# Layer norms and the seed of the query/key norm by two-source vector instructions, in a one-core ViT block

## The chip, the cores and the metric

The kernel runs on one core of one Trainium2 chip, in one launch. The metric is the device time of that core in microseconds (us), the median of several runs. TensorE multiplies matrices, VectorE, ScalarE and GpSimd do elementwise work, and SyncE issues the DMAs; all of them run side by side and wait for each other through semaphores. "Arena" in the profile is the kernel's one large allocation of on-chip memory (SBUF), "bank" one of the eight banks of PSUM, where TensorE writes.

## The reference, cut to what matters

The input is 64 images of 3 x 224 x 224. Each becomes 196 tokens of 192 channels, then passes one attention layer of 12 heads and one mixture-of-experts layer.

```python
# patches: the image plus its four shifts by half a patch, cut in 16 x 16 patches
t = (t - mu) * rsqrt(var + EPS) * gamma + beta
h = einsum('bnp,dp->bnd', t, W) + b                # 64 x 196 x 192
x = (h - mean(h)) / sqrt(var(h) + 1e-5)            # layer norm 1
q, k, v = x @ qkv_weight.T
q = (q - mean) / sqrt(var + EPS) * SCALE           # per head of 16 channels
k = (k - mean) / sqrt(var + EPS)
h = h + softmax(q k^T) v @ proj_weight.T
x = (h - mean(h)) / sqrt(var(h) + 1e-5)            # layer norm 2
h = h + gate * expert(x)                           # the one best of 3 experts an image
```

## The kernel before, in words

The program has two phases. The first goes over the 64 images and does patches, norms, attention and the gate's sums; the second goes over them again and does the expert products. Every engine has its own hand-written instruction order: a `step` function is called for each image (`over_images`: four steps written out, a loop of four images a turn, eight steps written out), and within one step the engine works on several images at different stages. In step n VectorE normalises the queries and keys of image n+1, the tokens of image n+2 (layer norm 1) and the result of image n-1 (layer norm 2). GpSimd adds the shifted images of image n+5 in three large additions (`add_rows` L495, `add_cols` L505, `add_own` L513), folds the squares of image n+3 (`sum_squares`, L540, L542, L544), and takes the inverse roots of all token norms (`inverse_root`: an addition at L523 and a power at L525).

196 tokens are held as two halves of 98 rows, so a norm of a 98 x 2 x 192 tile takes two instructions. `norm_stats` (L854, L860) finds mean and variance on VectorE, GpSimd makes the inverse root, and `norm_apply` (L863 to L869; the instruction is recorded as L867) subtracts the mean and multiplies by the root, both of them pointer operands of one value a row. It is called by `norm_tokens` (tile `y`, read by TensorE's `turn_y`, L1266) and by `norm_h1` (tile `y2`). Behind the first call in VectorE's order stands the residual (L980) with the statistics of its result; behind the second stands `norm_attn` (L963, L967), and then the next step's `sum_qk` (L908).

`norm_qk` takes the inverse root of 98 x 48 sums by Newton steps. Its first instruction (L917) makes the seed from the bits of the sum, read as an integer: -0.5 times it plus a constant. Between the Newton instructions (L923, L925, L929) stand six pieces of `low_x` (L845, 128 x 196 elements each), which belong to the patches of a later image. Then come the products L935, `low_y2` (L995), the token statistics (L875, L877, L879, the first of which waits for TensorE's L1258), `low_qk` (L944), `tokens` (L888) and the statistics of layer norm 1.

On GpSimd one step reads: the two roots for image n+2, `add_rows`, the root for image n-1, `add_cols`, `sum_squares`, `add_own`. None of its additions waits for one of the two norms' results; the roots wait for VectorE's statistics.

Of the kernel before, what the change touches and what calls it, by code (L numbers as in the profile page):

```python
# [7 lines left out]
I32 = mybir.dt.int32  # L8
ALU = mybir.AluOpType
# [8 lines left out]
D = 192  # L18
HEADS = 12
# [48 lines left out]
def wait(engine, sem, count):  # L68

    if not isinstance(count, int) or count > 0:  # L70
        engine.wait_ge(sem, count)


def build_vit(nc, own, opposite, tokW, tokGamma, tokBeta, tokB, qkvW, projW, gateW, W1, b1, W2, b2, out):
# [4 lines left out]
    T = G // 2  # L79
# [6 lines left out]
    with ExitStack() as ctx:  # L86
        def sem(name):
            return ctx.enter_context(nc.semaphore(name))
# [5 lines left out]
        def take(parts, *dims, dt=F32):  # L94

            n = 1
            for x in dims:
                n *= x
            words = n if dt in (F32, I32) else (n + 1) // 2
            words = (words + 7) // 8 * 8  # L100
            at = used[0]
            used[0] += words
            assert used[0] <= WORDS, used[0]
            v = arena[0:parts, at:at + (n if dt in (F32, I32) else n // 2)]
            if dt != F32:
                v = v.bitcast(dt)
            if len(dims) > 1:
                names = [f"d{k}" for k in range(len(dims))]
                v = v.rearrange("p (" + " ".join(names) + ") -> p " + " ".join(names), **dict(zip(names, dims)))
            return v  # L110
# [33 lines left out]
        tok_sh, sh1, sh2 = take(T, 2), take(T, 2), take(T, 2)  # L144
        qk_var = take(T, 4 * HEADS)
        qk_t = take(T, 4 * HEADS)
        h0 = [take(T, 2, D) for _ in range(4)]
        y = take(T, 2, D)
        yT = take(KC, 2, NKC * G, dt=F16)
# [4 lines left out]
        qk_rs = take(T, 4 * HEADS)  # L154
# [100 lines left out]
        qk_step = [sem(f"qk_step{n}") for n in range(3 * NEWTON + 1)]  # L255
# [214 lines left out]
        def _(pool):  # L470
# [3 lines left out]
            pool.memset(eps_tok, EPS * (S_X * S_W) ** 2)  # L474
            pool.memset(minus_half, -0.5)
            pool.memset(qk_sq, EPS_QK)
            pool.memset(ident, 0.0).then_inc(const_ready, 1)
            pool.memset(ident16, 0.0).then_inc(const_ready, 1)
            pool.wait_ge(const_ready, 2)
# [318 lines left out]
        def _(dve):  # L798
# [40 lines left out]
            def low_x(im, d, c=None):  # L839

                s = im.slot(d, 4)
                if not c:
                    wait(dve, x_high, im.upto(d))
                cs = slice(0, CB) if c is None else slice(c, c + 1)
                last = dve.scalar_tensor_tensor(x_halves[s][:, 1, cs], xcat[im.slot(d)][:, cs], S_X,  # L845
                                                x_halves[s][:, 0, cs], ALU.mult, ALU.subtract)
                if c is None or c == CB - 1:
                    last.then_inc(x_split, 1)
# [14 lines left out]
            def norm_apply(src, dst, mv, rstd, steps, dst_ready, im, d):  # L863

                wait(dve, steps[2], im.upto(d))
                for j in range(2):
                    last = dve.tensor_scalar(dst[:, j], src[:, j], mv[:, j, 0:1], rstd[:, j:j + 1],  # L867
                                             ALU.subtract, ALU.mult)
                last.then_inc(dst_ready, 1)  # L869

            def token_stats(im, d):
# [23 lines left out]
            def norm_tokens(im, d):  # L895

                wait(dve, yT_ready, im.upto(d - 1))
                norm_apply(h0[im.slot(d, 4)], y, mv1, rstd1, ln1_stat, y_ready, im, d)
# [12 lines left out]
            def norm_qk(im, d, ahead=False):  # L911


                wait(dve, qk_summed[0], im.upto(d))
                wait(dve, qk_summed[1], im.upto(d))

                dve.tensor_scalar(qk_rs.bitcast(I32), qk_var.bitcast(I32), -0.5, float(0x5F3759DF),  # L917
                                  ALU.mult, ALU.add).then_inc(qk_step[0], 1)
                for n in range(NEWTON):
                    if ahead:  # L920
                        low_x(im, 3, 2 * n)
                    wait(dve, qk_step[3 * n + 0], im.upto(d))
                    dve.scalar_tensor_tensor(qk_t, qk_rs, -0.5, qk_rs, ALU.mult, ALU.mult).then_inc(qk_step[3 * n + 1], 1)  # L923
                    wait(dve, qk_step[3 * n + 1], im.upto(d))
                    dve.tensor_tensor(qk_t, qk_t, qk_var, ALU.mult).then_inc(qk_step[3 * n + 2], 1)  # L925
                    if ahead:
                        low_x(im, 3, 2 * n + 1)
                    wait(dve, qk_step[3 * n + 2], im.upto(d))
                    dve.scalar_tensor_tensor(qk_rs, qk_t, 1.5, qk_rs, ALU.add, ALU.mult).then_inc(qk_step[3 * n + 3], 1)  # L929
                wait(dve, qk_step[3 * NEWTON], im.upto(d))  # L930

                wait(dve, qk_high[1], im.upto(d - 1))
                for j in range(2):
                    rs = qk_rs[:, j * 2 * HEADS:(j + 1) * 2 * HEADS].rearrange("p (a h) -> p a h", a=2)
                    last = dve.tensor_tensor(  # L935
                        qk_n[:, :, j * HEADS:(j + 1) * HEADS, :],
                        (Y, Z)[j][0:T, 0:2 * D].rearrange("p (a h e) -> p a h e", a=2, e=HD),
                        rs.unsqueeze(3).to_broadcast([T, 2, HEADS, HD]), ALU.mult)
                last.then_inc(qk_normed, 1)
# [47 lines left out]
            def norm_h1(im):  # L987

                wait(dve, y2T_ready, im.upto(-2))
                norm_apply(h1[im.slot(-1)], y2, mv2, rstd2, ln2_stat, y2_ready, im, -1)  # L990
# [53 lines left out]
            sum_qk(zero, 0, 0)  # L1044
            sum_qk(zero, 0, 1)
            norm_qk(zero, 0)
            low_x(zero, 1)
            low_qk(zero, 0, 0)
# [11 lines left out]
            def step(im, patches, prepare, project, finish):  # L1060
                if prepare:
                    sum_qk(im, 1, 0)
                    sum_qk(im, 1, 1)
                    norm_qk(im, 1, im.has(3))
# [39 lines left out]
            last = Image(dve, B, 0)  # L1104
# [451 lines left out]
```

## Time and profile before

| | |
|---|---|
| three runs | 1915.23, 1917.71, 1919.89 us (median 1917.71) |
| span of the profiled execution | 1910.4 us |
| TensorE, VectorE, ScalarE, GpSimd busy | 1693.9, 1613.5, 1087.9, 849.9 us |
| granted clock of TensorE, mean | 0.826 |
| the chain of waits, by engine | TensorE 38%, VectorE 34%, issue 18%, GpSimd 8% |
| images in the first phase | 64, the last L867 at 1541 us |

The profiled execution's own span is 1910.4 us, from its first to its last instruction; the runs' median lies 7.3 us above it. The profile gives for each instruction when it started and how long it took; an instruction that has started and is held up inside counts as busy. So a long duration can be work or waiting, and the same instruction's shortest duration tells them apart. A line "x2" of the timeline is two instructions in a row, with the time from the start of the first to the end of the last. The engines are PE (TensorE), PEld (its weight loads), DVE (VectorE), ACT (ScalarE) and POOL (GpSimd).

### The profile page before, as it was taken

To read this page: it belongs to the slowest core of one execution; us is meant where nothing else is said; L and a number is where in the kernel's file an instruction comes from. 1 tells how busy PE (TensorE), PEld (TensorE's weight loads), DVE (VectorE), ACT (ScalarE), POOL (GpSimd) and SP (SyncE) were. 2 spreads that over 40 slices of the span, in tenths; PEclk is the share of its full clock that TensorE was granted. 3 is DMA by queue.
4 is the path that set the end of the run, shared out by engine and by line. 5 is a ranking of instruction groups with operands and counts; after the bars stand their busy time and mean duration, and the time that the engine had idled before them with its cause. 6 is when DMAs were issued, how large, how long until landed. Compare 5 with 4: busy or idle time off the path is not lost.

```text
span 1910.4 us, 47365 instructions
## 1 busy us (share of the span) xinstructions
PE 1693.9 (89%) x16416; PEld 1329.8 (70%) x16416; DVE 1613.5 (84%) x3756; ACT 1087.9 (57%) x2313; POOL 849.9 (44%) x785
## 2 busy tenths in 40 slices
PE   3699898988899889899889998889898879999999
PEld 3466666666666666666666666666666569999999
DVE  6688988888888898888988888988888557777777
ACT  1456656656655555555656665565557535555554
POOL 6755555555555555555555555555552100000000
PEclk7677888787877787877887778787779579999999
DMA  4312222222222222222222222222211123323322
GB/s 136 122 66 70 81 72 83 71 71 69 69 69 69 72 69 69 69 69 69 75 88 72 72 69 69 69 72 69 70 43 49 48 57 88 88 83 89 86 84 80
DMA packets 75713, 142.41 MB, mean 75 GB/s; under 512 B 10471, under 2 KB 58537, under 8 KB 75627
## 3 DMA queue, kind: packets, MB, share of 16 engines
q1 hardware_dynamic: 75660, 141.72, 23.3%
q8 instruction: 31, 0.51, 0.1%
q14 instruction: 22, 0.18, 0.0%
HBM read 109.57 MB, written 32.11 MB: 74 GB/s over the span
## 4 chain that ended last, share of the span: by engine, by line
PE 38%; DVE 34%; issue 18%; POOL 8%; ACT 1%; DMA 0%; DVEq 0%; POOLq 0%; SPq 0%; ACTq 0%
PE bank L1484 10%; PE bank L1224 10%; PE bank L1233 9%; POOL arena L525 5%; DVE arena L845 5%; DVE arena L867 4%; PE bank L1318 3%; DVE arena L935 3%; DVE arena L908 3%; DVE arena L854 3%; POOL arena L523 2%; DVE arena L888 2%; DVE arena L925 2%; PE bank L1351 2%; PE bank L1340 2%
## 5 line engine op out<-in xcount | busy, mean ns | idle before, releaser
L1224 PE MATMUL bank<-arena 128*98 128x193 f16 (+2 forms) x4608 | 658.4, 309 | 32.2 <-DVE arena L902 14.9
L1224 PEld LDWEIGHTS bank<-arena 96*98 96x98 f16 (+1 forms) x4608 | 526.0, 149 | 157.1 <-issue 35.6
L867 DVE TENSOR_SCALAR arena<-arena 98x192 f32<-98x192 f32 x256 | 433.5, 1733 | 65.3 <-POOL arena L525 65.3
L659 ACT ACTIVATE arena<-bank 98x392 f32<-98x392 f32 x768 | 364.2, 499 | 162.2 <-PE bank L1318 154.9
L523 POOL TENSOR_TENSOR arena<-arena 98x2 f32<-98x2 f32 x192 | 56.3, 293 | 652.5 <-DVE arena L879 344.0
L1318 PE MATMUL bank<-arena 64*98 64x196 f16 x1536 | 247.9, 301 | 1.6 <-ACT arena L659 1.4
L1484 PE MATMUL bank<-arena 128*98 128x192 f16 x2304 | 221.1, 246 | 0.0
L1484 PEld LDWEIGHTS bank<-arena 128*98 128x98 f16 x2304 | 198.8, 124 | 0.0
L1233 PE MATMUL bank<-arena 128*128 128x196 f16 (+1 forms) x1920 | 195.9, 249 | 2.8 <-DMA arena<-y_scratch 2.8
L1318 PEld LDWEIGHTS bank<-arena 64*98 64x98 f16 x1536 | 109.0, 137 | 123.1 <-issue 86.9
L495 POOL TENSOR_TENSOR arena<-arena 128x1260 f32<-128x1260 f32 x64 | 183.7, 2870 | 6.1 <-DMA arena<-in_own 6.1
L1340 PE MATMUL bank<-arena 98*32 98x196 f32 x3072 | 183.9, 361 | 0.6 <-ACT arena L659 0.6
L1266 PE MATMUL bank<-arena 98*96 98x98 f32 x512 | 83.6, 297 | 111.2 <-DVE arena L867 82.6
L513 POOL TENSOR_TENSOR arena<-arena 128x1176 f32<-128x1176 f32 x64 | 171.3, 2677 | 0.3
L1233 PEld LDWEIGHTS bank<-arena 128*128 128x128 f16 (+1 forms) x1920 | 166.6, 98 | 3.2 <-issue 3.0
L634 ACT ACTIVATE arena<-arena 98x768 f16<-98x768 f32 x128 | 101.1, 838 | 105.6 <-DVE arena L935 105.6
L786 ACT ACTIVATE arena<-arena 128x392 f16<-128x392 f32 x192 | 101.8, 530 | 103.7 <-PE bank L1484 103.7
L1266 PEld LDWEIGHTS bank<-arena 98*96 98x96 f32 x512 | 53.0, 147 | 134.7 <-DVE arena L867 91.7
L625 ACT ACTIVATE arena<-bank 98x384 f32<-98x384 f32 x128 | 62.8, 490 | 142.7 <-PE bank L1224 141.5
L1174 DVE SCALAR_TENSOR_TENSOR arena<-arena 128x392 f16<-128x392 f32 x192 | 103.0, 563 | 48.1 <-ACT arena L786 48.1
L525 POOL TENSOR_TENSOR arena<-arena 98x2 f32<-98x2 f32 x192 | 135.5, 706 | 15.0
L505 POOL TENSOR_TENSOR arena<-arena 128x1176 f32<-128x1176 f32 x64 | 137.3, 2145 | 0.3
(107 smaller groups left out, 2494.8 us busy)
## 6 DMA issues: line engine op xcount, KB each, us to landing
arena<-in_opposite SPq DMA_DIRECT2D x64, 675.0 KB, 4.0
arena<-in_own SPq DMA_DIRECT2D x64, 588.0 KB, 5.0
h_scratch<-arena SPq DMA_DIRECT2D x64, 147.0 KB
arena<-h_scratch SPq DMA_DIRECT2D x64, 147.0 KB
out<-arena SPq DMA_DIRECT2D x64, 147.0 KB
y_scratch<-arena SPq DMA_DIRECT2D x128, 49.0 KB, 1.9
y_scratch<-arena SPq DMA_DIRECT2D x64, 98.0 KB, 2.1
arena<-y_scratch SPq DMA_DIRECT2D x64, 98.0 KB, 2.4
```

The costliest lines, as they stand in the source:

```text
L495: pool.tensor_tensor(row_sum, opp_x[s][:, :, 0:SIDE, :], opp_x[s][:, :, 1:OPP, :], ALU.add).then_inc(rows_added, 1)
L505: pool.tensor_tensor(xcat[s].rearrange("p c (r q) -> p (c r) q", q=SIDE), rows[:, :, 0:SIDE], rows[:, :, 1:OPP], ALU.add).then_inc(cols_ad ...
L513: pool.tensor_tensor(flat, flat, own_x[s], ALU.add).then_inc(xcat_ready, 1)
L525: pool.tensor_tensor(dst, shifted, minus_half, ALU.pow).then_inc(done, 1)
L659: act.activation(prob[h], S[h % 2][0:T, 0:2 * G], ACT.Exp, scale=HD ** 0.5 / (S_QK * S_QK)).then_inc(prob_ready[h], 1)
L867: last = dve.tensor_scalar(dst[:, j], src[:, j], mv[:, j, 0:1], rstd[:, j:j + 1], ALU.subtract, ALU.mult)
L1224: last = pe.matmul(dst, left(a, k), right(b, k)[:, cols], start=(n == 0), stop=(n == len(pairs) - 1))
L1233: last = pe.matmul(dst, left(x_half, w_half, chunk, slice(0, rows)), right(x_half, w_half, chunk, slice(0, rows)), start=(n == 0), stop=(n ...
L1266: last = pe.transpose(dst[0:KC, k * G + j * T:k * G + (j + 1) * T], src[:, j, k * KC:(k + 1) * KC], ident[0:T, 0:T])
L1318: last = pe.matmul(S[h % 2][0:T, k * G:(k + 1) * G], kT[s][rows, h // 2, k * T:(k + 1) * T], qT[s][rows, h // 2, :], start=True, stop=True)
L1340: last = pe.matmul(dst[HW * q:HW * (q + 1), 0:G], val[s][:, k, h], prob[h][:, k * G:(k + 1) * G], start=(k == 0), stop=(k == 1))
L1484: last = pe.matmul(bank[3 + 2 * s + j][0:T, 0:D], hidT[m][:, a, c * G + j * T:c * G + (j + 1) * T], w2_sel[s][:, b, 2 * m + c], start=(m = ...
```

## The change

The instruction of `norm_apply` becomes a `scalar_tensor_tensor`: the mean stays a pointer operand, and the inverse root becomes a second tensor operand, one value a row broadcast over the 192 columns. The seed of `norm_qk` becomes a `scalar_tensor_tensor` too: its constant is read from a new tile, `root_seed`, of 98 x 48 values, which GpSimd fills once at the start. Shapes, waits and semaphores stay as they are.

```diff
@@ -144,6 +144,7 @@
         qk_t = take(T, 4 * HEADS)
+        root_seed = take(T, 4 * HEADS)
@@ -474,6 +475,7 @@
             pool.memset(qk_sq, EPS_QK)
+            pool.memset(root_seed, float(0x5F3759DF))
             pool.memset(ident, 0.0).then_inc(const_ready, 1)
@@ -864,8 +866,9 @@
                 for j in range(2):
-                    last = dve.tensor_scalar(dst[:, j], src[:, j], mv[:, j, 0:1], rstd[:, j:j + 1],
-                                             ALU.subtract, ALU.mult)
+                    last = dve.scalar_tensor_tensor(dst[:, j], src[:, j], mv[:, j, 0:1],
+                                                    rstd[:, j:j + 1].to_broadcast([T, D]),
+                                                    ALU.subtract, ALU.mult)
                 last.then_inc(dst_ready, 1)
@@ -914,8 +917,8 @@
-                dve.tensor_scalar(qk_rs.bitcast(I32), qk_var.bitcast(I32), -0.5, float(0x5F3759DF),
-                                  ALU.mult, ALU.add).then_inc(qk_step[0], 1)
+                dve.scalar_tensor_tensor(qk_rs.bitcast(I32), qk_var.bitcast(I32), -0.5, root_seed,
+                                         ALU.mult, ALU.add).then_inc(qk_step[0], 1)
```

## Rows read from the trace of the kernel before

**Rows 1.** The page's first part: busy us (share of the span) and instructions.

```profile
PE 1693.9 (89%) x16416; PEld 1329.8 (70%) x16416; DVE 1613.5 (84%) x3756; ACT 1087.9 (57%) x2313; POOL 849.9 (44%) x785
```

**Rows 2.** Groups by line: names, shapes, count | busy us, mean ns | idle before.

```profile
L867 DVE TENSOR_SCALAR arena<-arena 98x192 f32<-98x192 f32 x256 | 433.5, 1733 | 65.3 <-POOL arena L525 65.3
L917 DVE TENSOR_SCALAR arena<-arena 98x48 int32<-98x48 int32 x64 | 65.5, 1023 | 6.8
```

**Rows 3.** Windows, three images: us, busy by engine, granted clock, DMA share, GB/s.

```profile
235.91:260.36 24.45, 22.72 (x192) 16.86 (x191) 20.95 (x52) 13.80 (x30) 13.33 (x12) 0.71 0.21 68
861.19:884.06 22.87, 20.89 (x206) 15.42 (x205) 20.92 (x52) 14.88 (x36) 13.14 (x12) 0.85 0.21 72
1181.60:1205.94 24.34, 22.62 (x192) 16.81 (x192) 20.94 (x52) 13.80 (x30) 13.33 (x12) 0.72 0.20 68
```

**Rows 4.** Timeline of one image: start us, us, engine, line, operation.

```profile
916.57 2.86 POOL L495 TENSOR_TENSOR arena<-arena 128x1260 f32<-128x1260 f32 x1
916.71 2.83 DVE L867 TENSOR_SCALAR arena<-arena 98x192 f32<-98x192 f32 x1 [0.80 <-POOL arena L525]
919.47 0.37 DVE L867 TENSOR_SCALAR arena<-arena 98x192 f32<-98x192 f32 x1
...
922.33 2.15 POOL L505 TENSOR_TENSOR arena<-arena 128x1176 f32<-128x1176 f32 x1
922.47 3.50 DVE L867 TENSOR_SCALAR arena<-arena 98x192 f32<-98x192 f32 x1 [0.34 <-POOL arena L525]
924.43 1.42 POOL L540 TENSOR_TENSOR arena<-arena 128x588 f32<-128x588 f32 x1
925.89 0.75 DVE L867 TENSOR_SCALAR arena<-arena 98x192 f32<-98x192 f32 x1
925.93 0.60 POOL L542 TENSOR_TENSOR arena<-arena 128x196 f32<-128x196 f32 x1
...
927.16 2.68 POOL L513 TENSOR_TENSOR arena<-arena 128x1176 f32<-128x1176 f32 x1
928.60 1.28 DVE L917 TENSOR_SCALAR arena<-arena 98x48 int32<-98x48 int32 x1
```

**Rows 5.** Timeline of the first images, VectorE and GpSimd, where they overlap.

```profile
19.18 1.42 POOL L540 TENSOR_TENSOR arena<-arena 128x588 f32<-128x588 f32 x1 [2.37 <-ACT arena L603]
19.26 2.58 DVE L845 SCALAR_TENSOR_TENSOR arena<-arena 128x1176 f16<-128x1176 f32 x1
20.68 1.62 POOL L542 TENSOR_TENSOR arena<-arena 128x196 f32<-128x196 f32 x1
...
22.73 0.65 DVE L1030 SCALAR_TENSOR_TENSOR arena<-arena 96x384 f32<-96x384 f32 x1
22.93 3.16 POOL L495 TENSOR_TENSOR arena<-arena 128x1260 f32<-128x1260 f32 x1
...
74.19 0.35 DVE L845 SCALAR_TENSOR_TENSOR arena<-arena 128x196 f16<-128x196 f32 x1
74.31 2.77 POOL L513 TENSOR_TENSOR arena<-arena 128x1176 f32<-128x1176 f32 x1
74.46 2.69 DVE L923 SCALAR_TENSOR_TENSOR arena<-arena 98x48 f32<-98x48 f32 x1
```

**Rows 6.** Pairs without a hold on the timeline, and groups by line.

```profile
913.48 0.74 DVE L888 SCALAR_TENSOR_TENSOR arena<-bank,arena 98x192 f32<-98x192 f32 x2
1444.46 0.67 DVE L867 TENSOR_SCALAR arena<-arena 98x192 f32<-98x192 f32 x2 [0.80 <-POOL arena L525]
...
L888 DVE SCALAR_TENSOR_TENSOR arena<-bank,arena 98x192 f32<-98x192 f32 x128 | 47.5, 412 | 12.8 <-POOL arena L525 5.7
L967 DVE TENSOR_TENSOR arena<-bank,arena 98x192 f32<-98x192 f32 x128 | 39.8, 353 | 2.2
```

**Rows 7.** Timeline of VectorE in the last of the long images.

```profile
1187.40 0.16 DVE L875 TENSOR_SCALAR arena<-bank 98x2 f32<-98x2 f32 x1 [1.11 <-PE bank L1258]
```

**Rows 8.** Timeline of VectorE's first instruction of work.

```profile
5.56 1.36 DVE L810 TENSOR_TENSOR arena<-arena 128x1152 f32<-128x1152 f32 x1 [5.41 <-DMA arena<-in_tok_beta]
```

## The prediction

> **What bounds the kernel now.** I read the busy shares first, then the groups by line, then one image in order of time. The shares name no owner: TensorE is busy 89% of the span, VectorE 84%, GpSimd 44% [rows 1]. The groups by line do: the 256 normalising instructions of L867 take 1,733 ns each, and the 64 seed instructions of L917 1,023 ns [rows 2], though a pair of L867 takes 0.67 us when GpSimd is quiet, with the step of 0.30 from one to the next that [rows 4] shows some 0.37 to 0.38 each [rows 6]. So most of their time is waiting inside the instruction.
>
> One image shows for what [rows 4]. GpSimd's L495 runs from 916.57 to 919.43; the first L867 of the pair for `y` starts at 916.71, with L495 already running, and ends at 919.54, 0.11 after it. The second ends 0.30 later, at 919.84. The second place is the pair for `y2`: its first instruction starts at 922.47 under L505, stays held through L540 too (to 925.85) and ends at 925.97; its second is held through L542. Third, the seed starts at 928.60 and ends at 929.88, 0.04 after L513 ends (929.84). VectorE and GpSimd evidently shut each other out of something, and the later one waits.
>
> The three places do not count alike, for they lie on a ring that closes once an image (22.87 us, 861.19 to 884.06 [rows 3]): end of the `y` pair, residual L980, its statistics, GpSimd's root L525 (the `y2` pair waits for it), L505, L540, L542, L544, L513, the seed, the rest of the query/key norm, the token statistics, another root, L495, and the `y` pair again. From L505 to L513 the ring is on GpSimd, back to back. The `y2` pair is beside the ring: it ends at 926.64, and what VectorE does after it only leads to a seed that waits 1 us for L513 anyway. Of L867's long times, then, the `y` pair's and not the `y2` pair's sets the period. TensorE is close behind: in 8 images of the 57 of the steady stretch (236 to 260 the first, 1182 to 1206 the last) its granted clock is 0.71 to 0.72, between the levels of 1.2 and 2.4 GHz, L875 waits 1.1 us or so for it, and the image takes 24.3 to 24.5 us instead of 22.87 [rows 3, 7].
>
> **Does the new form escape the lock?** This decides the sign. The new instruction reads two operands from the on-chip memory, the data and the broadcast root, where the old one reads one tensor. The trace has such two-source instructions against GpSimd's additions [rows 5]. L845 (1176 elements) starts at 19.26 under L540, which ends at 20.60, and takes 2.58 us: it ends 1.24 after it. L923 (48 elements) starts at 74.46 under L513, which ends at 77.08, takes 2.69 and ends at 77.15, 0.07 after it. So two-source instructions are held as well, and after the release they need 0.02 us and 1.04 ns an element. The Trainium skill says this too, and it is its rule that speaks against the change (SBUF — State Buffer, "Who interferes with whom"): a VectorE instruction with two inputs in SBUF contends with a GpSimd instruction that reads SBUF, as one in a two-port mode does. The trace agrees (1.24 and 0.07 us after the release). The same section says that an instruction with at most one such input outside those modes contends with nothing; by that rule, if a broadcast did not count as an input, the change would be a large gain, which is the second rival below.
>
> **Part by part, an image:**
> - The `y` pair. Now it ends 0.41 after L495 (919.84 less 919.43) [rows 4]. The new first one ends 0.02 + 192 x 1.04 ns = 0.22 after the release. The step from one to the next is taken from L888, which has the same 192 elements and one pointer scalar: a pair in 0.74, 0.41 each, so 0.33 [rows 6]. The pair ends 0.55 after L495, **+0.14**. Below: the old step, 0.30, +0.11. Above: no overlap at all, 0.22 + 0.41, +0.22.
> - The `y2` pair. Who is let in between two additions that stand back to back? The old L867 is passed over at L505 to L540 [rows 4]. The two-source instructions were not: L1030 (384 elements) waited, finished at 23.38, and L495, started at 22.93, took 3.16 instead of 2.86; L845 (196 elements) got in ahead of L513, which took 2.77 instead of 2.68 [rows 4, 5]. So the first new one gets in after L505, ends at 924.47 + 0.22 = 924.69 and lengthens L540 by **+0.10**, as the 196-element case did. The second finds L540 waiting and loses, ends 0.22 after it; L542 isn't delayed, since L845 let L542 (20.68, 1.62) end 0.46 after its own end, so 0.22 + 0.46 = 0.68 after L540, and now L542 ends at 926.53, 0.68 after L540 as well. The pair ends near 926.17 instead of 926.64. That 0.47 us buys nothing: L967 and the sums come earlier and the seed waits longer for L513. VectorE's busy time by the profile falls by about a microsecond here, off the ring, but GpSimd's chain, which is on it, grows by 0.10. Below: the new form is passed over as the old one, 0. Above: both get in ahead of L540, 0.22 + 0.33 - 0.11 = +0.44.
> - The seed. It now ends 0.04 after L513 and would end 0.02 + 48 x 1.04 ns = 0.07 after: **+0.03**, below 0. Above, the bound is the same, since nothing else stands between L513's end and it.
> - The fill of `root_seed` on GpSimd stands behind the fill of `qk_sq` in the first 2 us, and VectorE starts at 5.56, released by a DMA [rows 8]: 0. If that DMA were early, it would cost its own 0.1 us once. No DMA, semaphore or queue position changes; the waits of L867 and L917 are the old ones, and behind them stand L980, L963 and L845, which move with them as counted.
>
> Sum: 0.14 + 0.10 + 0.03 = 0.27 us an image. How many images? L867's excess is 433.5 - 256 x 0.38 = 336 us [rows 2], an image's is 2.83 + 0.37 + 3.50 + 0.75 less four of 0.38, 5.9 [rows 4]: 57 images, 15.4 us. The seven or so without GpSimd's additions pay two unheld pairs each, 0.41 + 0.33 = 0.74 against 0.67: 1.0 us. In the 8 long images TensorE hides L540's and the seed's 0.13: -1.0. So +15.4 us on the profiled execution's span: 1910.4 + 15.4 = 1925.8. The runs' median, 1917.7, is 7.3 above that span, so **1933 us**, 0.8% more.
>
> For unheld instructions the Trainium skill gives (N + 151) / 0.96 ns for an fp32 two-tensor instruction (VectorE: DVE Perf Modes, the section on the TRN2 errata), 357 ns at 192; the trace has 353 for L967. Half the elements in the two-port mode would be 257 by the same form; the trace's unheld L867 has about 380. By the page's figures each normalisation would lose 100 ns, two on the ring 0.2 us an image and the sum about 1936; by the trace much of that is hidden in the pointer scalars, and the trace decides.
>
> **The rivals.**
> - The new form is passed over at L505 as the old one is: 0.17 an image, +10, 1927 us. For it: the old form's 3.50 us. Against: L1030 and the L845 at 74.19.
> - Not slower: a broadcast operand doesn't take the shared path. Then the `y` pair is done 0.74 us after it starts, at 917.45, and the ring goes by GpSimd's own queue: the next root stands behind L495, so it could start at 919.43 instead of 921.39, 1.96 us an image earlier, x57 = 112 us: 1806 us. It decides as soon as the second source is read without the lock. TensorE's 20.89 busy of 22.87 [rows 3] allows it just about. The seed gains only 0.2 of this, as L845 right behind it has two sources. Against: L1030's first operand was itself broadcast (48 sums over 16 columns each), and it was held.
> - The dips of TensorE's clock fall otherwise on a longer image. A long image costs 1.45; none of them would be -12 against the forecast, 1921 us, twice as many +12, 1945. Nothing in the profile of before tells which.
> - Both instructions of the `y2` pair get in ahead of L540: 0.61 an image, +35, 1953 us. Against: the second of the L1030 pair was held by L495.
>
> **How the numbers follow.** The forecast (0.27 an image, with up to some long images more or less) 0.68; passed over 0.10; both ahead 0.05; no long images 0.08; no lock for the broadcast 0.09. The bounds of the unknown costs alone give 0.11 x 57 = 6 to 0.69 x 57 = 39, 1924 to 1957; with the clock's share I hold 1921 to 1950, which leaves out the no-lock case and the upper end. A measurement of this kernel tells about 0.2%, 3.8 us, from no change. Faster is the no-lock case, 0.09; same is half of the case without long images and a little of the lowest bounds, 0.06; slower 0.85.
>
> **What would show it.** The first L867 of the `y` pair still near 2.9 us and its pair ending 0.55 after L495; the first of the `y2` pair 2.2 us instead of 3.5, the second 1.5 instead of 0.75, and L540 1.52 instead of 1.42; the seed still ending just behind L513; an image of 23.15 us. The mean of L867 would fall to about 1.65 us and VectorE's busy share with it, while the time rises. Wrong it would be if L867 came out near 0.4 us with L495 running beside it, or if L875 turned out to wait for TensorE in most images.

## The result and the profile after

The changed kernel takes 1930.3 us (median of 4 runs, 1927.0 to 1932.2) against 1917.1 of the kernel before (4 runs beside it): ratio 1.0065, 95% interval 1.0051 to 1.0079. A second comparison gave 1.0066 (1.0043 to 1.0089). The forecast was 1933 us and slower.

The shares and the groups of the profile after, whose span is 1927.3 us, answering [rows 1, 2]:

```profile
PE 1724.9 (89%) x16416; PEld 1354.5 (70%) x16416; DVE 1639.4 (85%) x3756; ACT 1091.0 (57%) x2313; POOL 852.3 (44%) x786
...
L869 DVE SCALAR_TENSOR_TENSOR arena<-arena 98x192 f32<-98x192 f32 x256 | 454.2, 1813 | 65.7 <-POOL arena L527 65.7
...
L920 DVE SCALAR_TENSOR_TENSOR arena<-arena 98x48 int32<-98x48 int32 x64 | 67.3, 1052 | 7.1
```

Two lines were added ahead of GpSimd's code and one in the norm, so L867 is L869 here and L917 is L920; GpSimd's L495, L505, L540, L542 and L513 are L497, L507, L542, L544 and L515. The norm's instruction did not get rid of its waiting: 1,813 ns in the mean, where it was 1,733. One image in order of time, the counterpart of [rows 4]:

```profile
923.62 2.87 POOL L497 TENSOR_TENSOR arena<-arena 128x1260 f32<-128x1260 f32 x1
923.76 2.94 DVE L869 SCALAR_TENSOR_TENSOR arena<-arena 98x192 f32<-98x192 f32 x1 [0.80 <-POOL arena L527]
923.76 3.27 DVE L869 SCALAR_TENSOR_TENSOR arena<-arena 98x192 f32<-98x192 f32 x2 [0.80 <-POOL arena L527]
...
929.53 2.15 POOL L507 TENSOR_TENSOR arena<-arena 128x1176 f32<-128x1176 f32 x1
929.67 3.59 DVE L869 SCALAR_TENSOR_TENSOR arena<-arena 98x192 f32<-98x192 f32 x1 [0.20 <-POOL arena L527]
929.67 4.27 DVE L869 SCALAR_TENSOR_TENSOR arena<-arena 98x192 f32<-98x192 f32 x2 [0.20 <-POOL arena L527]
931.63 1.42 POOL L542 TENSOR_TENSOR arena<-arena 128x588 f32<-128x588 f32 x1
...
934.37 2.67 POOL L515 TENSOR_TENSOR arena<-arena 128x1176 f32<-128x1176 f32 x1
935.91 1.19 DVE L920 SCALAR_TENSOR_TENSOR arena<-arena 98x48 int32<-98x48 int32 x1
```

The reader is to see three things. The first L869 of the `y` pair is held until L497 ends (926.49) and ends 0.21 after it, at 926.70; the pair ends at 927.03, 0.54 after L497 instead of 0.41. The first of the `y2` pair is held through both L507 and L542 (3.59 us), and L542 still takes its 1.42: it was not let in between them. The seed ends at 937.10, 0.06 to 0.07 after L515.

An image outside the long ones, from the end of one seed to the next, takes 23.08 us in the mean (49 images) against 22.89 before (51). Cut at the instructions of the ring, the mean of each piece (us, worked out from the starts and durations of the trace):

| piece of the ring | before | after |
|---|---|---|
| end of the seed to the token statistics | 4.54 | 4.54 |
| these to GpSimd's `add_rows` | 5.04 | 5.05 |
| `add_rows` itself | 2.86 | 2.86 |
| its end to the residual (the `y` pair lies here) | 0.329 | 0.467 |
| residual to `add_cols` | 2.57 | 2.57 |
| `add_cols` to `add_own` (the `y2` pair lies beside it) | 4.83 | 4.84 |
| `add_own` itself | 2.68 | 2.68 |
| its end to the end of the seed | 0.047 | 0.066 |

Of the 0.19 us, 0.138 are the `y` pair, 0.019 the seed, 0 the `y2` pair. Some 0.03 lie in steps of about 0.01 or less over the other pieces, whose instructions are the same; the kernel with the `y2` pair alone (below) has 0.02 of it too, and where it comes from is open. 57 images of 0.19 make 10.8 us of the 13.

Most of the rest comes with the long images, and with them goes an error of mine: the trace of before has 6 of them among its 57 steady images, not 8. Here are, after the change, an ordinary image and a long one, the first 3 us of each, and what VectorE waits for in the long one (answering [rows 3, 7]):

```profile
867.84:890.89 23.05, 21.59 (x183) 14.98 (x181) 20.19 (x52) 12.99 (x26) 13.15 (x12) 0.70 0.21 71
1123.24:1148.59 25.35, 23.48 (x198) 17.37 (x196) 21.12 (x51) 14.31 (x31) 13.35 (x12) 0.71 0.20 65
...
867.84:870.84 3.00, 3.00 (x41) 2.68 (x42) 2.90 (x16) 1.78 (x3) 0.00 (x0) 1.00 0.55 191
1123.24:1126.24 3.00, 3.00 (x19) 2.52 (x18) 2.90 (x15) 2.24 (x7) 0.00 (x0) 0.50 0.57 157
...
1129.85 0.16 DVE L878 TENSOR_SCALAR arena<-bank 98x2 f32<-98x2 f32 x1 [2.01 <-PE bank L1261]
```

(Windows: us, busy of PE, PEld, DVE, ACT, POOL, granted clock, DMA share, GB/s; then one line of the timeline.) After the change there are 8 long images of 24.5 to 25.4 us. The mean clock does not mark them: it is 0.70 in the ordinary image and 0.71 in the long one. What differs is where the slow stretch lies. In the ordinary image TensorE has 2.4 GHz in the first 3 us and does 41 matmuls; in the long one it has 1.2 GHz and does 19, and VectorE then waits 2.01 us for the matmul of the token statistics.

### The profile page after: what moved, and what is told of

Read it like the earlier page. It is cut to its first block, busy times and chain, and to the rows that moved or that the text cites. A ratio compares the mean times of both kernels' runs of the same rounds, so it can differ in the third digit from the quotient of the medians.

```text
span 1927.3 us, 47366 instructions
## 1 busy us (share of the span) xinstructions
PE 1724.9 (89%) x16416; PEld 1354.5 (70%) x16416; DVE 1639.4 (85%) x3756; ACT 1091.0 (57%) x2313; POOL 852.3 (44%) x786
## 4 chain that ended last, share of the span: by engine, by line
PE 35%; DVE 34%; issue 20%; POOL 9%; ACT 1%; DMA 0%; DVEq 0%; POOLq 0%; SPq 0%; ACTq 0%
PE bank L1487 10%; PE bank L1227 9%; PE bank L1236 9%; POOL arena L527 6%; DVE arena L847 4%; DVE arena L869 4%; DVE arena L856 3%; DVE arena L938 3%; DVE arena L911 3%; PE bank L1321 3%; POOL arena L525 3%; DVE arena L891 2%; DVE arena L928 2%; PE bank L1354 2%; DVE arena L905 2%
## 5 line engine op out<-in xcount | busy, mean ns | idle before, releaser
L1227 PE MATMUL bank<-arena 128*98 128x193 f16 (+2 forms) x4608 | 688.7, 318 | 27.7 <-DVE arena L847 13.1
L1227 PEld LDWEIGHTS bank<-arena 96*98 96x98 f16 (+1 forms) x4608 | 548.1, 154 | 161.1 <-issue 34.9
L869 DVE SCALAR_TENSOR_TENSOR arena<-arena 98x192 f32<-98x192 f32 x256 | 454.2, 1813 | 65.7 <-POOL arena L527 65.7
L497 POOL TENSOR_TENSOR arena<-arena 128x1260 f32<-128x1260 f32 x64 | 183.9, 2873 | 8.1 <-DMA arena<-in_own 8.1
L515 POOL TENSOR_TENSOR arena<-arena 128x1176 f32<-128x1176 f32 x64 | 171.8, 2685 | 0.3
L618 ACT ACTIVATE arena<-bank 96x392 f16<-96x392 f32 x128 | 62.5, 488 | 136.4 <-PE bank L1269 136.4
```

Of the source, the lines that this page charges most:

```text
L497: pool.tensor_tensor(row_sum, opp_x[s][:, :, 0:SIDE, :], opp_x[s][:, :, 1:OPP, :], ALU.add).then_inc(rows_added, 1)
L515: pool.tensor_tensor(flat, flat, own_x[s], ALU.add).then_inc(xcat_ready, 1)
L869: last = dve.scalar_tensor_tensor(dst[:, j], src[:, j], mv[:, j, 0:1], rstd[:, j:j + 1].to_broadcast([T, D]), ALU.subtract, ALU.mult)
L1227: last = pe.matmul(dst, left(a, k), right(b, k)[:, cols], start=(n == 0), stop=(n == len(pairs) - 1))
```

## The experiments

**Which part costs.** Two kernels put the new form into one place each.

```diff
+                    if dst is y:        # e1; e2 has y2 here
+                        last = dve.scalar_tensor_tensor(dst[:, j], src[:, j], mv[:, j, 0:1],
+                                                        rstd[:, j:j + 1].to_broadcast([T, D]), ...)
+                    else:
                         last = dve.tensor_scalar(dst[:, j], src[:, j], mv[:, j, 0:1], rstd[:, j:j + 1], ...)
```

> The two-source form in the pair for y alone; the pair for y2 and the seed stay as before. Theory (the y pair lies on the ring, the rest hardly): the pair ends 0.54 to 0.55 us after L495 ends instead of 0.41, the image takes 23.01 us instead of 22.87, and 57 such images make 8 us: a time of 1925 us, ratio 1.004, give or take 1.45 us for each long image more or less (6 before, 8 after the change). Rival (the time came from the y2 pair's longer hold, 3.59 against 3.50 us, and from the seed): the image stays at 22.87 us and the ratio at 1.000.

> The two-source form in the pair for y2 alone. Theory (beside the ring): its first instruction takes 3.59 us instead of 3.50, the pair ends 0.1 us later, the image stays at 22.87 us, ratio 1.000 within 0.001. Rival (what VectorE does behind it, the sums and the seed, is late by as much): 0.1 us an image, 6 us, ratio 1.003.

By time both gave nothing: 0.9999 (0.9980 to 1.0018) and 0.9998 (0.9979 to 1.0018). By the trace, the `y` pair ends 0.54 us after `add_rows` and an image outside the long ones takes 23.05 us, so the pair's own step is there to the hundredth (0.14 of the image's 0.16); but only 1 of the 57 images is long, against 6, which gives back 7 of the 9 us. With the `y2` pair alone the first instruction takes 3.59 us and the image 22.91, of which the ring's pieces give nothing to the pair; 4 images are long. The theory of the ring holds in the traces, and my forecast of e1's time, 1925 us, missed the long images; from e1's time alone the rival would have looked right.

> The two-source seed alone, both norm pairs as before. Theory: it ends 0.066 us after GpSimd's add_own instead of 0.046, the image goes from 22.87 to 22.89 or 22.90, 1 to 2 us in all: ratio 1.0007, not to be told from 1 by time; where it departs from that, the number of long images in its profile will say by how much, 1.45 us each against 6 before. Rival (the seed's new source costs more than its length, for instance because the fill of its constant or the integer form is slow): over 0.1 us an image, ratio over 1.003.

```diff
-                dve.tensor_scalar(qk_rs.bitcast(I32), qk_var.bitcast(I32), -0.5, float(0x5F3759DF), ...)
+                dve.scalar_tensor_tensor(qk_rs.bitcast(I32), qk_var.bitcast(I32), -0.5, root_seed, ...)
```

Ratio 1.0032 (1.0013 to 1.0050). The seed ends 0.066 us after `add_own`, as expected, and the image takes 22.94 us; 9 images are long. 57 x 0.05 = 2.8 us and three long images more at 1.45 = 4.4 us give 7, and the ratio is 6. By its ratio the rival would have been met (over 1.003) and the theory's 1.0007 missed; by the image, 0.05 longer and not over 0.1, the rival is out. The seed's own price is 0.02 us an image.

The three ratios add up to +0.0029, less than half of the +0.0065 of the whole change, so by time alone the parts don't make the whole. By the traces they do: the three images are longer by 0.16, 0.02 and 0.05 us, 13 us over 57 images, and their long images take 7.3 and 3.0 us back and add 3.8; that leaves 6.6 us, or 0.0034.

**The whole change again, and the kernel before twice more,** for the number of long images:

> The changed kernel again, beside the seed alone on the same chip. Theory: an image takes 23.06 us outside the long ones as in its first profile, against 22.87 before (0.19 x 57 = 11 us), and the long images, which TensorE's clock makes, are again 8 of 57 (they were 1 of 57 at 23.03 us with the y pair alone): ratio 1.0055 to 1.008. Rival (the first ratio, 1.0065, was mostly the luck of one chip; with the y pair alone it was 0.9999): ratio under 1.003 and another number of long images in the second profile.

> The kernel before, profiled once more, for the long images. Theory (their number hangs on where TensorE's low-clock stretches fall, and an image's length moves them): outside them an image takes 22.87 to 22.91 us as before; the number of long ones is between 4 and 9 of 54 and need not be the 6 of the first profile. Rival (the number belongs to the kernel): 6 again.

> The kernel before a third time, for the same question: a spread of the number of long images between three profiles of one program. By the theory it differs in at least one of the three, 1.45 us of time for each.

| profile | image outside the long ones, us | long images of 57 | extra of these over the median image, us |
|---|---|---|---|
| before, three profiles | 22.89, 22.89, 22.89 | 6, 8, 6 | 8.9, 11.6, 8.8 |
| after, two profiles | 23.08, 23.06 | 8, 6 | 12.3, 9.5 |
| e1, `y` alone | 23.05 | 1 | 1.5 |
| e2, `y2` alone | 22.91 | 4 | 5.8 |
| e6, seed alone | 22.94 | 9 | 12.6 |

The whole change came out again at 1.0066 with 6 long images; I had expected 8 again. The ring's length repeats to 0.02 us between profiles of one program. The number of long images doesn't: in three profiles of before it is 6, 8 and 6, and the whole change stays within that. But it isn't the same chance for all programs either. Over its 12 runs e1 takes as long as the kernel before, though each of its images is 0.16 us longer, 9 us in all, so few long images must be usual for e1. The change's own price is the ring's 10 to 11 us, and the long images put about 1 or 2 on top in the mean; with so few profiles that mean is not sharp.

What makes an image long can be read from the eleven profiles with images of about 23 us (the eight of this table, and those of e4, e7 and e10 below). In each of the 72 long images TensorE's clock is at 1.2 GHz when the seed ends, where the image begins, and stays there for at least 3.2 us. In none of the other 555 does such a stretch reach beyond 2.8 us. Their mean clock is no sign: 0.71 to 0.72 in the long ones, and in the kernel before 20 of the 51 ordinary ones have 0.70 to 0.72 as well. So an image is long when a slow stretch falls on its start. In e1 the places of these stretches repeat every four images almost throughout, and only once reach that far; why a length of 23.05 us does this and 22.94 doesn't is not settled, and no run moved a stretch on purpose.

**Why was the first of the `y2` pair passed over?** L1030 and L944 had been let in ahead of L495, which took 3.16 us both times, so two runs made the pair more like them.

```diff
-                    last = dve.scalar_tensor_tensor(dst[:, j], src[:, j], mv[:, j, 0:1],
-                                                    rstd[:, j:j + 1].to_broadcast([T, D]), ...)
+                        last = dve.scalar_tensor_tensor(dst[:, j], src[:, j], 0.0,          # e4
+                                                        rstd[:, j:j + 1].to_broadcast([T, D]), ...)
+                        last = dve.scalar_tensor_tensor(dst[:, j], src[:, j], 0.0,          # e7
+                                                        tok_bias, ...)
```

> The changed kernel with the mean left out of the y2 pair: the pointer operand becomes the constant 0, the broadcast root stays (so the result of layer norm 2 is another one). It asks why the first instruction of the y2 pair is passed over at the step from L505 to L540, where L1030 and L944, which have a constant there, were let in between L544 and L495. Theory A (the pointer is what makes it late for the handover): the first takes 2.2 us and ends 0.22 us after the addition add_cols, and the addition after it, 1.42 us, becomes 1.52. Theory B (GpSimd keeps the path between these two additions whatever VectorE brings): 3.5 to 3.6 us and 1.42 as in the changed kernel. Its time is that of the changed kernel within 3 us by B, and up to 6 us more by A.

> The changed kernel with a y2 pair that has neither a pointer operand nor a broadcast one: constant 0 for the mean and a full 98 x 192 tile (the patch bias) for the root, so layer norm 2 is another computation. The instruction then has the form of L1030 and L944, which got in between L544 and L495. Theory B (it lies with GpSimd's additions: between add_cols and the first fold the path isn't given up to anyone): the first of the pair takes 3.5 to 3.6 us as with the pointer left out alone. Theory C (the broadcast operand loses the handover): it takes 2.2 us, the first fold 1.52.

The timeline of e4, without the pointer:

```profile
812.52 2.15 POOL L507 TENSOR_TENSOR arena<-arena 128x1176 f32<-128x1176 f32 x1
812.65 3.60 DVE L870 SCALAR_TENSOR_TENSOR arena<-arena 98x192 f32<-98x192 f32 x1 [0.19 <-POOL arena L527]
814.62 1.42 POOL L542 TENSOR_TENSOR arena<-arena 128x588 f32<-128x588 f32 x1
```

In e7, with neither, the same three instructions take 2.15, 3.60 and 1.42 us.

Neither operand matters: 3.60 and 1.42 in both, and in both 58 of the 59 instructions that wait under `add_cols` are passed over, as in the changed kernel. Theories A and C are out; of the three B is left, that it lies with the two additions. (Each of the two kernels ran once, so only their traces count here.) But B does not hold wholly: in the third image of the traces of before and after, the second instruction of the `y` pair did end behind `add_cols` and ahead of the first fold's end (at 88.64 + 2.30 and 89.54 + 2.30 us). There the fold after it took 1.54 us in the changed kernel, 0.12 more, about the +0.10 that the prediction had put on every image. What decides the handover is open.

**Is it the second read path?** The old one-source operation has a form that also writes a sum. The Trainium skill (SBUF — State Buffer, "Who interferes with whom") leaves this form out of those that can enter a two-port mode.

```diff
                     last = dve.tensor_scalar(dst[:, j], src[:, j], mv[:, j, 0:1], rstd[:, j:j + 1],
-                                             ALU.subtract, ALU.mult)
+                                             ALU.subtract, ALU.mult, accum_out=spare_sum[:, j:j + 1])
```

> Both norm pairs as the old one-source instruction, but with an accumulated sum written to a spare 98 x 2 tile that nobody reads; this is meant to keep one source without the second port. Seed as before. Theory (the hold comes from the second read path, by two-port mode or by a second source): no hold, 0.4 us each with L495 and L505 running beside them, the y pair done 2.3 us earlier; the ring then goes through GpSimd's own queue, about 1.96 us an image shorter, or is met by TensorE (20.9 us busy of 22.87): about 1,810 us, and up to 1,850 if TensorE's clock falls more often; ratio 0.945 to 0.965. Rival (any VectorE instruction with a pointer operand and its input in SBUF is held by GpSimd's additions): L867 stays near 1.7 us and the time at 1,917 to 1,930 us.

In this form, as I read it, the second operation only makes the sum, so the kernel leaves the product with the root out of both norms. From the timeline of VectorE and of GpSimd:

```profile
818.43 0.47 DVE L868 TENSOR_SCALAR_CACHE_REDUCE arena<-arena 98x192 f32<-98x192 f32 x1 [0.82 <-POOL arena L526]
...
818.27 2.88 POOL L496 TENSOR_TENSOR arena<-arena 128x1260 f32<-128x1260 f32 x1
```

0.47 us with the 2.88 us addition running beside it: no hold, and the trace agrees with the page. It has both pointer operands, so the rival that a pointer operand with the input in SBUF brings the hold is out. The time is 1862.8 us, ratio 0.9697 (0.9674 to 0.9719): less gain than the 0.945 to 0.965 that I expected. Its images alternate between 16.9 to 17.8 and 26.0 to 26.9 us, 22.1 in the mean, with TensorE's clock low in the long ones (0.58 to 0.69).

The kernel before has instructions that bear on the same question. All of these but the first L967 run wholly beside L513 (927.16 to 929.84, [rows 4]), right ahead of the seed, which is held by it:

```profile
926.90 0.62 DVE L967 TENSOR_TENSOR arena<-bank,arena 98x192 f32<-98x192 f32 x2
927.44 1.05 DVE L908 TENSOR_REDUCE arena<-arena 98x24 f32<-98x408 f32 x2
```

The second L967 (start 927.18, 0.35 us) reads two tensors, but one of them from PSUM; L908 reads one, from SBUF. In the steady stretch L967 was beside an addition 57 times and took 0.35 us at most, L908 114 times and 0.58 at most. So the sorting is: held are the one-source `tensor_scalar` and instructions with two sources in SBUF; not held are the form with the sum, the reduction, and two sources of which one is in PSUM. This is what a second read path from SBUF would do; no trace shows the path itself.

**A norm that is not held.** The form leaves one operation for the output, so the norm becomes two steps: the mean is subtracted while GpSimd makes the root, and the product comes after it.

```diff
+            def one_source(dst, src, by, op, done):
+                for j in range(2):
+                    last = dve.tensor_scalar(dst[:, j], src[:, j], by[:, j:j + 1], None,
+                                             op, ALU.add, accum_out=spare_sum[:, j:j + 1])
+                last.then_inc(done, 1)
...
             def stats_tokens(im, d):
                 norm_stats(h0[im.slot(d, 4)], h0_ready, bn1, mv1, ln1_stat, im, d)
+                wait(dve, yT_ready, im.upto(d - 1))
+                norm_centre(h0[im.slot(d, 4)], y, mv1, ln1_stat, centred1, im, d)
             def norm_tokens(im, d):
-                wait(dve, yT_ready, im.upto(d - 1))
-                norm_apply(h0[im.slot(d, 4)], y, mv1, rstd1, ln1_stat, y_ready, im, d)
+                norm_apply(y, rstd1, ln1_stat, centred1, y_ready, im, d)
```

Three kernels: both norms so (e8), `y` alone (e9, the diff above), `y2` alone (e10).

> The kernel before with each norm in two steps of the accumulating one-source form, which was not held in the run with one source: subtract the mean right behind the statistics, while GpSimd makes the root (VectorE sat idle 0.80 us there), multiply by the root later. It computes the whole norm. Theory (with the hold gone TensorE sets the time): VectorE's four more instructions an image, 0.39 us each, lie in its free time, no instruction of the norms takes over 0.5 us, and the time is within 1% of the one-source run's 1863 us: 1850 to 1880, ratio 0.96 to 0.98. Rival (the added VectorE work comes onto the path between the y pair's root and the matmuls that wait for it): 0.8 us an image more, 1905 us and over, ratio 0.99 or more.

> The split, one-source norm of the version before this one for y alone; the y2 pair is the old instruction and is held as before. Theory (of the two norms only y is on the ring): almost all of the gain, since the ring goes by GpSimd's queue now, 22.9 less 1.96 us or what TensorE allows: ratio 0.965 to 0.980 against 0.965 with both. Rival (the holds add up, whichever pair they fall on, 2.7 us for y and 3.2 for y2): about half of it, 0.982 to 0.990.

> The same for y2 alone; the y pair is held as before. Theory (y2 beside the ring): its instructions take 0.4 us each instead of 3.5 and 0.75, VectorE's busy time falls by some 3 us an image, and an image stays at 22.9 us: ratio 0.998 to 1.003. Rival (the holds add up): 0.980 to 0.985.

| | us | ratio to before, 95% interval |
|---|---|---|
| e8, both | 1853.3 | 0.9647 (0.9621 to 0.9674) |
| e9, `y` alone | 1827.6 | 0.9533 (0.9508 to 0.9559) |
| e10, `y2` alone | 1921.1 | 1.0027 (1.0008 to 1.0046) |

e8 came out as expected, e9 with more gain than the 0.965 to 0.980 of its theory, e10 within its theory. e10 is the plainest sign of what lies beside the ring. Its groups by line:

```profile
L881 DVE TENSOR_SCALAR arena<-arena 98x192 f32<-98x192 f32 x128 | 195.9, 1570 | 50.7 <-POOL arena L527 50.7
...
L868 DVE TENSOR_SCALAR_CACHE_REDUCE arena<-arena 98x192 f32<-98x192 f32 x256 | 94.6, 406 | 8.5 <-POOL arena L527 0.6
```

Its `y2` instructions (L868) take 406 ns each, and VectorE is busy 122 us less from 120 to 1435 us than before (1052 against 1174); an image outside the long ones takes 22.89 us as before, and 8 of 57 are long. Nothing is gained. In e9 the same cure on the `y` pair takes the image to 20.92 us in the mean outside the long ones (42 of 57), 1.96 less; the prediction's second rival had 1.96 for a `y` pair that isn't held. Windows of the steady stretch, first e8 (all of it, one of its longest images, one of its shortest):

```profile
120.00:1380.00 1260.00, 1164.88 (x10932) 847.86 (x10930) 980.48 (x3569) 793.78 (x1726) 760.42 (x690) 0.80 0.22 74
519.20:545.57 26.37, 23.73 (x183) 16.80 (x184) 18.61 (x63) 13.46 (x29) 16.48 (x14) 0.63 0.24 75
501.55:519.20 17.65, 16.66 (x193) 12.48 (x192) 16.01 (x64) 13.83 (x32) 9.93 (x10) 1.00 0.28 93
```

and e9 (all of it):

```profile
120.00:1400.00 1280.00, 1125.49 (x11370) 841.57 (x11370) 1101.55 (x3359) 820.29 (x1794) 769.10 (x711) 0.88 0.23 74
```

With both norms free the images are uneven: 14 of 57 take 17.6 us (the clock at 1.00, which is 2.4 GHz), 19 take 20.2 to 21.9, 24 take 24.6 to 26.4 (the clock at 0.63 in the longest), 21.93 in the mean. With the `y2` pair still held by GpSimd they are nearly even, most 20.9 and 15 of 57 from 22.1 to 23.5, 21.33 in the mean, and the granted clock is 0.88 instead of 0.80. So freeing the second pair too costs 26 us by the medians, 22 by the ratios. The `y2` pair's hold does one thing more: in e9 it keeps the seed late, which then starts 1.44 us into `add_own` and is held (1.28 us) in most images. In e8's 17.6 us images the seed starts 1.1 us ahead of `add_own` and takes 0.46, so the third hold is gone with the second. That the even pace is why the clock stays up is what the rows suggest; no run here takes the two apart. e9 is the fastest kernel of this study, 4.7% under the kernel before.

## Why the prediction was right, point by point

- **The ring and its two places.** Right. The `y` pair was put at 0.14 an image and measured 0.138, the seed at 0.03 and measured 0.02; e1, e2, e6, e9 and e10 show each place by itself. The `y` pair's first instruction was foreseen near 2.9 us (2.94), the unheld pair at 0.74 (0.74 in the trace of after, for the pair that starts at 1459.60 us, when GpSimd has no additions left).
- **Does the new form escape the lock?** The rows from the first images [rows 5] answered it: held, with 0.02 us and 1.04 ns an element after the release. 192 elements gave 0.21 to 0.22, 48 gave 0.06 to 0.07. The rival with no lock for a broadcast operand is out; what it said of the ring (1.96 us an image) came true only once the `y` pair had a form that isn't held (e9).
- **The `y2` pair.** Wrong, and it is the term that failed: "L1030 waited, finished at 23.38, ... L845 got in ahead of L513 ... So the first new one gets in after L505 ... and lengthens L540 by +0.10". It was passed over, as the old form is, in 58 of 59 cases, and L542 stayed at 1.42. The second of my two precedents was not one: before that L513 there was a pause (L505 ended at 74.23, L513 started at 74.31), since it waits for the addition before it. The case was on the list as a rival, 0.17 an image and 1927 us, with a chance of 0.10; it is this one that happened. By it VectorE's mean for the instruction rises to 1,813 ns instead of falling to 1,650.
- **The count and the edges.** 57 images is what the trace has. The sum for the profiled execution was +15.4; it is +16.9, but by another way: 10.8 of the steady images outside the long ones, 3.5 of two more long ones, the rest ahead of and behind the steady stretch (the first `y` norm starts 1.1 us later, which no part of the change explains; between the three profiles of before the steady stretch begins at 121.5, 123.4 and 125.4 us, so this is within their scatter).
- **The long images.** The number was misread (8 for 6), and so was their mark: a granted clock of 0.71 to 0.72 is found in ordinary images too, and what counts is whether the slow stretch covers the image's start. Their spread was set aside as a rival of its own, though it acts on every run: between 1 and 9 of 57 over the kernels, 1.45 us each. That is as large as the effect to be predicted, and it is why e1's ring step of 9 us could not be seen in its time.
- **The size.** 1933 against 1930.3: the forecast's +0.8% against +0.65%. That it is so close is luck. The handover's +0.10 an image, 5.7 us, did not come; 0.03 an image of drift, about 2 us, and two more long images, 3.5 us, which the sum did not have, stand in its place. The mechanism is right for the `y` pair and the seed, and the sign with it; the case that the forecast's number rested on did not happen.

## What to carry to other kernels

An instruction far longer than its shortest is waiting inside. Look at what runs beside it, and before exchanging the form, look in the trace for any instruction of the new form in the same company: the warm-up, where nothing is yet in step, has such pairs. Then ask which of the long instructions lies on the ring that closes an image. The one beside it can be freed at no gain, as e10 shows, or at a loss, as e8 against e9. And where a clock may be low, ask where in the image the slow stretch lies, not only how low the mean is.

## What was not expected of the hardware

- VectorE's fp32 one-source instruction on 192 columns with two pointer operands takes 0.37 to 0.38 us unheld, hardly less than the two-source one (0.40 to 0.42). The form with a sum takes 0.41 with one pointer operand and 0.47 with two, and a read of 0.08; of the three it alone runs beside GpSimd's additions.
- A waiting VectorE instruction was passed over between two back-to-back additions of GpSimd (1176 and 588 columns) in all steady images but was let in between others (3.16 for 2.86 us, [rows 5]). Neither a pointer nor a broadcast operand makes the difference.
- Freeing a second pair of instructions made the kernel slower (e8 against e9), with TensorE's granted clock down from 0.88 to 0.80.
- An image with a mean granted clock of 0.70 can have its ordinary length (23.05 us), and one with 0.71 can take 25.35: all long images, and no others, have the 1.2 GHz stretch reach at least 3.2 us into the image.
